# First sums in result banks that stand free, another order at the head, the norm's epsilon carried in its statistics, and 15 unused products ahead of the first weight

### What is the reference?

```python
# L0, for x of (64, 32, 256); H = 1024
attn = softmax(einsum('btd,bTd->btT', x @ Wq, x @ Wk) * V ** -0.5)
attn_out = einsum('btT,bTd->btd', attn, x @ Wv) @ Wp + bp
cms_out = gelu(attn_out @ cW1 + cb1) @ cW2 + cb2 + one_hot(codes, V)[:, None, :]
modifier = gelu(concatenate([attn_out, cms_out], -1) @ mW1 + mb1) @ mW2 + mb2
x = clip(x + cms_out + modifier, 0.0, 1.0)
# L1, L2, L3, each with its own weights, chosen by the batch's role
h = gelu(einsum('bsh,bhk->bsk', x, W_down[role]) + b_down[role][:, None, :])
y = x + einsum('bsk,bkh->bsh', h, W_up[role]) + b_up[role][:, None, :]
mean, var = mean(y), mean(square(y - mean))
x = (y - mean) * rsqrt(var + 1e-5) * gamma[role][:, None, :] + beta[role][:, None, :]
```

### What does the change do?

First sums: the turned input of a window that starts ("S") goes to bank 2 instead of bank 6 for windows from 4 on, and the turned hidden rows of a mixed window ("M") go to bank 3 or 5 instead of 7, with new waits that hand these banks back to the results of the core. VectorE adds the first sum at the end of the window's starting spot instead of at the head of the next. The norm: a third triple (0, 0, 256 x epsilon) stands beside the two that the statistics write, so that their aggregation gives variance plus epsilon and the separate addition falls away; the triples are set by small memsets on VectorE. The head: ScalarE and TensorE do the turning of the second group ("X", 1) ahead of the first scores' exponent and products ("S", 0), VectorE and ScalarE take the first weight chunks in another order, one chunk's load no longer waits for the rows of the second group, and the low half of the attention output waits for one high half at a time. TensorE does 15 products of the identity with itself into bank 5 before it waits for the first weight.

```diff
@@ -140,9 +140,8 @@
                 self.up_bias = sb(f"up_bias{n}", [P, V])
                 self.x = sb(f"window_x{n}", [P, V])
                 self.y = sb(f"window_y{n}", [P, V])
-                self.stats = sb(f"stats{n}", [P, 6])
+                self.stats = sb(f"stats{n}", [P, 9])
                 self.moments = sb(f"moments{n}", [P, 2])
-                self.var = sb(f"var_eps{n}", [P, 1])
                 self.rstd = sb(f"rstd{n}", [P, 1])
                 self.w_in = [sem(f"adapter_w_in{n}_{k}") for k in range(2)]
                 self.rows_in = sem(f"adapter_rows_in{n}")
...
@@ -279,8 +278,8 @@
         base_ready = sem("base_ready")
         mod_summed = sem("mod_summed")
         x1_ready = sem("x1_ready")
-        filled = {b: sem(f"filled{b}") for b in (6, 7)}
-        emptied = {b: sem(f"emptied{b}") for b in (6, 7)}
+        filled = {b: sem(f"filled{b}") for b in (2, 3, 5, 6, 7)}
+        emptied = {b: sem(f"emptied{b}") for b in (2, 3, 5, 6, 7)}
         mixed_in = [sem(f"mixed_in{w}") for w in MIXED]
         stage_in = [sem(f"stage_in{s}") for s in range(STAGES)]
@@ -350,11 +349,18 @@
             return [(w, at // 4 + 1) for w, at in turns(wave, spot) if at % 4 == 3 and 1 <= at // 4 + 1 < LAYERS]
-        def bank_of(kind, w):
-            return {"U": 6, "T": 7, "S": 6, "D": 7, "M": 7}[kind]
+
+
+        def bank_of(kind, w, layer=0):
+            if kind == "S" and w >= SLOTS:
+                return 2
+            if kind == "M":
+                return 3 if w % SLOTS + 4 * layer < HB - 2 else 5
+            return {"U": 6, "T": 7, "S": 6, "D": 7}[kind]
         use, order = {}, {}
         used = {b: 0 for b in filled}
+        used_after = {}
         kinds = {k: 0 for k in "UDMST"}
         for wave in WAVES:
             for spot in range(SPOTS):
@@ -362,10 +368,11 @@
                                        [("M", *d) for d in downs(wave, spot) if d[0] in MIXED] +
                                        [("S", w, 0) for w in starts(wave, spot)] +
                                        [("T", *t) for t in turned(wave, spot)]):
-                    use[kind, w, layer] = used[bank_of(kind, w)]
+                    use[kind, w, layer] = used[bank_of(kind, w, layer)]
                     order[kind, w, layer] = kinds[kind]
-                    used[bank_of(kind, w)] += 1
+                    used[bank_of(kind, w, layer)] += 1
                     kinds[kind] += 1
+            used_after[wave] = dict(used)
         items = sorted((n, w, layer) for (kind, w, layer), n in order.items() if kind == "D")
         def item(w, layer):
@@ -440,6 +447,7 @@
                     if n == EARLY:
                         for t in range(GT):
                             sp.wait_ge(first_rows_in[t], 16)
+                    if n == EARLY + 1:
                         sp.wait_ge(x_in[1], 16 * GT)
                     if n >= STAGES:
                         sp.wait_ge(chunk_lo, n - STAGES + 1)
@@ -619,7 +627,7 @@
                 for w, layer in ups(wave, spot):
                     slot, k = slot_of(w), item(w, layer)
                     pool.wait_ge(slot.var_ready, k + 1)
-                    pool.tensor_tensor(slot.rstd[:, :], slot.var[:, :], minus_half[:, :], ALU.pow)\
+                    pool.tensor_tensor(slot.rstd[:, :], slot.moments[:, 1:2], minus_half[:, :], ALU.pow)\
                         .then_inc(slot.rstd_ready, 1)
             for wave in range(NM):
...
@@ -762,10 +770,10 @@
             first_half("X", 1)
             chunks(1, 2)
             first_half("Y", 0)
+            chunks(2, 3)
             first_half("Y", 1)
-            chunks(2, 3)
+            attention_part("X", 1)
             attention_part("S", 0)
-            attention_part("X", 1)
             chunks(3, 4)
             attention_part("Y", 1)
             attention_part("Z", 0)
@@ -899,8 +907,8 @@
                         ins = dve.transpose(a.pd[quarter(q), :, quarter(q)], a.expd[quarter(q), :, :])
                     ins.then_inc(pd_ready, 1)
                 if stage_name == "B":
-                    dve.wait_ge(at_hi_ready, VB * (g + 1))
                     for vb in range(VB):
+                        dve.wait_ge(at_hi_ready, VB * g + vb + 1)
                         dve.scalar_tensor_tensor(at_lo[:, g % 2, vb, :], a.banks[vb][:, :], bias[:, BP + vb:BP + vb + 1],
                                                  at_hi[:, g % 2, vb, :].bitcast(F32), ALU.add, ALU.subtract)\
                             .then_inc(at_lo_ready, 1)
@@ -949,13 +957,6 @@
                     dve.wait_ge(slot.centred, k + 1)
                     dve.scalar_tensor_tensor(slot.x[:, :], slot.y[:, :], slot.rstd[:, :], slot.rows[:, 1, :],
                                              ALU.mult, ALU.add).then_inc(slot.x_ready, 1)
-                for w in starts(wave, spot - 1):
-                    slot, b = slot_of(w), bank_of("S", w)
-                    dve.wait_ge(slot.rows_in, 16 * row_loads(w, 0))
-                    dve.wait_ge(filled[b], use["S", w, 0] + 1)
-                    if w >= SLOTS:
-                        dve.wait_ge(slot.stored, 16 * (w // SLOTS))
-                    dve.tensor_tensor(slot.x[:, :], bank[b][:, 0:V], slot.up_bias[:, :], ALU.add).then_inc(emptied[b], 1)
                 for w, layer in ups(wave, spot):
                     slot, k = slot_of(w), item(w, layer)
                     dve.wait_ge(filled[6], use["U", w, layer] + 1)
@@ -969,14 +970,26 @@
                 for w, layer in ups(wave, spot):
                     slot, k = slot_of(w), item(w, layer)
                     dve.wait_ge(emptied[6], use["U", w, layer] + 1)
-                    dve.bn_stats(slot.stats[:, :], slot.y[:, :]).then_inc(slot.stats_step, 1)
-                    dve.wait_ge(slot.stats_step, 2 * k + 1)
-                    dve.bn_aggr(slot.moments[:, :], slot.stats[:, :]).then_inc(slot.stats_step, 1)
-                    dve.wait_ge(slot.stats_step, 2 * k + 2)
-                    dve.tensor_scalar(slot.var[:, :], slot.moments[:, 1:2], EPS, None, ALU.add).then_inc(slot.var_ready, 1)
+                    dve.bn_stats(slot.stats[:, 0:6], slot.y[:, :]).then_inc(slot.stats_step, 1)
+                    dve.wait_ge(slot.stats_step, k + 1)
+                    dve.bn_aggr(slot.moments[:, :], slot.stats[:, :]).then_inc(slot.var_ready, 1)
+                    dve.wait_ge(slot.var_ready, k + 1)
                     dve.wait_ge(slot.rows_in, 16 * row_loads(w, layer))
                     dve.scalar_tensor_tensor(slot.y[:, :], slot.y[:, :], slot.moments[:, 0:1], slot.rows[:, 0, :],
                                              ALU.subtract, ALU.mult).then_inc(slot.centred, 1)
+                for w in starts(wave, spot):
+                    slot, b = slot_of(w), bank_of("S", w)
+                    dve.wait_ge(slot.rows_in, 16 * row_loads(w, 0))
+                    dve.wait_ge(filled[b], use["S", w, 0] + 1)
+                    if w >= SLOTS:
+                        dve.wait_ge(slot.stored, 16 * (w // SLOTS))
+                    dve.tensor_tensor(slot.x[:, :], bank[b][:, 0:V], slot.up_bias[:, :], ALU.add).then_inc(emptied[b], 1)
+
+            def eps_sets(tiles):
+
+                for tile in tiles:
+                    dve.memset(tile.stats[:, 6:8], 0.0).then_inc(eps_ready, 1)
+                    dve.memset(tile.stats[:, 8:9], V * EPS).then_inc(eps_ready, 1)
             def last_sum(tail):
                 dve.wait_ge(tail.loaded, 16 * 3)
@@ -985,13 +998,12 @@
             def last_stats(tail, layer):
                 dve.wait_ge(tail.up_done, layer + 1)
-                dve.bn_stats(tail.stats[:, :], tail.sum_bank[:, 0:V]).then_inc(tail.stats_step, 1)
+                dve.bn_stats(tail.stats[:, 0:6], tail.sum_bank[:, 0:V]).then_inc(tail.stats_step, 1)
             def last_centre(tail, layer):
-                dve.wait_ge(tail.stats_step, 2 * layer + 1)
-                dve.bn_aggr(tail.moments[:, :], tail.stats[:, :]).then_inc(tail.stats_step, 1)
-                dve.wait_ge(tail.stats_step, 2 * layer + 2)
-                dve.tensor_scalar(tail.var[:, :], tail.moments[:, 1:2], EPS, None, ALU.add).then_inc(tail.var_ready, 1)
+                dve.wait_ge(tail.stats_step, layer + 1)
+                dve.bn_aggr(tail.moments[:, :], tail.stats[:, :]).then_inc(tail.var_ready, 1)
+                dve.wait_ge(tail.var_ready, layer + 1)
                 dve.scalar_tensor_tensor(tail.y[:, :], tail.sum_bank[:, 0:V], tail.moments[:, 0:1],
                                          tail.rows[:, layer, 0, :], ALU.subtract, ALU.mult).then_inc(tail.centred, 1)
@@ -1002,10 +1014,10 @@
                                          ALU.mult, ALU.add).then_inc(tail.x_ready, 1)
             sorted_roles()
-            dve.wait_ge(first_rows_in[GT - 2], 16)
-            chunks(0, 2)
             sorted_tables()
-            chunks(2, 3)
+
+            dve.wait_ge(half_y_done, 1)
+            chunks(0, 3)
             attention_part("S", 0)
```

(50 more changed lines are left out.)

### What did one profiled run look like?

How to read it: one execution, slowest core, us unless ns; L and a number is a source line. 1 busy time by engine, 2 the same in 40 slices (tenths; PEclk the granted TensorE clock), 3 DMA queues, 4 the chain that set the end, 5 groups by cost and what they waited for, 6 DMA issues and landing times.

```text
span 387.8 us, 6519 instructions
## 1 busy us (share of the span) xinstructions
PE 351.9 (91%) x2206; PEld 279.8 (72%) x2206; DVE 201.2 (52%) x516; ACT 167.2 (43%) x333; POOL 67.9 (18%) x95
## 2 busy tenths in 40 slices
PE   3969999999999899999999979989978999899873
PEld 2746688677776667788676757757868998889752
DVE  5164266322342746564374646544666777663564
ACT  3444685332552454534155444333344444454221
POOL 1710400000030101012310110022312135110311
PEclk9999999999999999999999999999999999999999
DMA  6459990381010231321266982514534445258001
GB/s 208 146 196 319 123 150 7 73 192 36 2 54 0 66 98 56 98 67 41 73 189 181 262 259 70 171 41 147 147 110 126 150 132 161 61 166 320 33 0 30
DMA packets 30660, 46.16 MB, mean 119 GB/s; under 512 B 4889, under 2 KB 15330, under 8 KB 30626
## 3 DMA queue, kind: packets, MB, share of 16 engines
q1 hardware_dynamic: 28834, 41.67, 39.1%
q0 software_dynamic: 1440, 3.93, 3.2%
q10 hardware_dynamic: 352, 0.13, 0.1%
HBM read 43.61 MB, written 4.48 MB: 124 GB/s over the span
## 4 chain that ended last, share of the span: by engine, by line
PE 69%; DVE 14%; ACT 7%; issue 5%; POOL 4%; DMA 1%; DVEq 0%; POOLq 0%; ACTq 0%
PE bank L290 9%; PE bank L292 9%; PE bank L291 9%; PE bank L1215 7%; PE bank L1220 6%; PE bank L1216 6%; PE bank L1145 4%; PE bank L1235 3%; PE bank L1119 3%; PE bank L1256 3%; POOL rstd L622 2%; DVE h_lo L913 2%; ACT h_full L700 2%; ACT h_hi L704 2%; PE bank L1279 2%
## 5 line engine op out<-in xcount | busy, mean ns | idle before, releaser
L700 ACT ACTIVATE h_full<-bank,bias 128x512 f32<-128x512 f32 (+1 forms) x80 | 48.2, 602 | 119.6 <-PE bank L292 107.2
L913 DVE TENSOR_TENSOR h_lo<-h_full,h_hi 128x512 fp32r<-128x512 f32 (+1 forms) x80 | 46.8, 584 | 63.0 <-ACT h_hi L704 58.5
L622 POOL TENSOR_TENSOR rstd<-var_eps,minus_half 128x1 f32<-128x1 f32 x42 | 30.1, 716 | 186.4 <-DVE var_eps L976 186.0
L704 ACT ACTIVATE h_hi<-h_full 128x512 fp32r<-128x512 f32 (+1 forms) x80 | 43.7, 546 | 2.6
L966 DVE TENSOR_TENSOR window_y<-bank,window_x 128x256 f32<-128x256 f32 x42 | 17.8, 423 | 50.0 <-PE bank L1235 38.9
L1215 PE MATMUL bank<-h_hi,m_hi 128*128 128x512 f32 (+1 forms) x80 | 31.1, 398 | 0.7 <-ACT h_hi L704 0.6
L1215 PE MATMUL bank<-h_hi,c_hi 128*128 128x512 f32 (+1 forms) x80 | 31.0, 396 | 0.8 <-ACT h_hi L704 0.6
L290 PE MATMUL bank<-at_hi,c_hi 128*128 128x512 f32 (+1 forms) x80 | 29.6, 370 | 0.7 <-DVE at_lo L904 0.7
L290 PE MATMUL bank<-at_hi,m_hi 128*128 128x512 f32 (+1 forms) x80 | 29.8, 373 | 0.0
L594 POOL DMA_INDIRECT xr<-in_x,row_idx x16 | 16.9, 1056 | 71.9 <-PE bank L1138 60.6
L291 PE MATMUL bank<-at_hi,m_lo 128*128 128x512 f32 (+1 forms) x80 | 28.2, 353 | 0.0
(11 more groups left out here) (188 smaller groups left out, 713.5 us busy)
## 6 DMA issues: line engine op xcount, KB each, us to landing
adapter_w<-packed_w SPq DMA_DIRECT2D x48, 256.5 KB, 3.6
adapter_rows<-packed_rows SPq DMA_DIRECT2D x36, 256.0 KB, 3.5
mixed_w<-packed_w SPq DMA_DIRECT2D x12, 256.5 KB, 5.0
stage<-in_L_cond_mW SPq DMA_DIRECT2D x6, 512.0 KB, 7.1
stage<-in_L_cond_cW SPq DMA_DIRECT2D x4, 512.0 KB, 4.6
last_w<-packed_w SPq DMA_DIRECT2D x2, 769.5 KB, 5.1
up_bias<-in_L_cond_b_up SPq DMA_DIRECT2D x12, 128.0 KB, 6.3
adapter_rows<-packed_rows SPq DMA_DIRECT2D x24, 64.0 KB
```

The source lines that it names most:

```text
L622: pool.tensor_tensor(slot.rstd[:, :], slot.var[:, :], minus_half[:, :], ALU.pow)\
L700: act.activation(h_full[:, n % 2, rows], bank[n % 2][:, rows], ACT.Gelu, bias=bias[:, b:b + 1])\
L704: act.activation(h_hi[:, n % 2, rows], h_full[:, n % 2, rows], ACT.Copy).then_inc(h_hi_ready, 1)
L913: dve.tensor_tensor(h_lo[:, n % 2, rows], h_full[:, n % 2, rows], h_hi[:, n % 2, rows].bitcast(F32), ALU.subtract).then_inc(h_lo_ready, 1)
```

### How long did it take before?

| | |
|---|---|
| time, median of 3 | 390.05 us (388.98 to 391.95) |
| profiled execution, its own time | 389.6 us |
| span of the profile | 387.8 us |
| granted TensorE clock, mean | 0.994 |
| PE busy | 351.9 us (91%), 2206 matmuls |
| DVE busy | 201.2 us (52%) |
| ACT busy | 167.2 us (43%) |
| POOL busy | 67.9 us (18%) |
| chain that ended last, by engine | PE 69%, DVE 14%, ACT 7%, issue 5%, POOL 4%, DMA 1% |

### What was predicted before the run?

The prediction took TensorE to bound the kernel between head and end (351.9 of 387.8 us busy), so its idle time counts, plus the last windows' serial chain. 5.8 + 2.5 + 1.2 + 1.8 = 11.3 us, counted as 10.5: 379.5 us, range 375.5 to 385.0.

### What happened to the run time?

Run time went down by 3.6%.

The kernel after takes 375.85 us (median of 4, 375.12 to 377.15) beside 389.63 us of the kernel before on the same chip: ratio 0.964, 95% interval 0.9602 to 0.9678, or 13.8 us less. The profiled execution of after took 377.15 us, with a span of 375.3 us; that of before had 387.8 us.

A forecast was written before the change was run, and what follows sets the result against it.

The forecast's parts named there:

- First sums: TensorE's six waits for VectorE's first sum to free bank 6, 6.8 us in all: 5.8 us taken as gained.
- Mixed windows: Turning products' 4.0 us wait for mixed windows' hidden rows in bank 7: about 2.5 us back, ScalarE's instructions being the same.
- Norm: Last windows: six norms one behind another, each about 0.21 us shorter without the addition of epsilon, 1.2 us together.
- Head: Fold at the start: unused products warm TensorE (up to 1.4 us), earlier second-group turning cuts a 2.2 us wait; 1.8 us together.
- Uncovered waits: Waits for the hidden blocks and for rows from DMA, uncovered by the change: gain counted as 10.5 us, not 11.3 us.
- The way to a slower kernel: VectorE holds back hidden blocks' low halves by 1.5 us at ten starts: 395 us; chance 0.02 for slower by over 1%.

### Why was the prediction right, and which of its terms were not?

The forecast was 379.5 us, 10.5 us less than before, and 375.85 us was measured, 13.8 us less than the 389.63 us of before on that chip. The direction and the main cause held; the sizes of the terms did not. The result lies only 0.35 us inside the lower end of the range (375.5 to 385.0 us), and the errors of the terms partly cancel: the mixed windows gave more than was taken, the head and the norm less.

**The main cause** is that work of two kinds passed through the same two result banks, and TensorE had to wait for the reader of one before it could write the other. The adapter layers run in windows of 128 rows, woven between the core's products. Each window's first sum (turned input plus bias) shared one bank with the up products, and the turned hidden rows of the two windows of mixed roles shared another. The new banks and the earlier first sum alone, on the otherwise unchanged kernel, took 379.24 us: 10.4 us of the 13.8 us. Of the other 3.4 us, the profiled executions of before and after place 0.84 us in the last windows and 0.75 us in the head; the rest isn't placed. The Trainium skill, "PSUM — Partial Sum Buffer", section "PSUM bank collisions raise a hardware error", says that accesses of two engines to one bank have to be kept apart by semaphores, by bank (or bank and group of 32 partitions) and not by address. The kernels here do so by bank, and the traces show what it costs in waits: 6.8 us for the first sums and 4.0 us for the mixed windows in the kernel before.

**First sums: taken at 5.8 us, measured at 6.2 us.** The forecast was that TensorE's six waits for the first sum (6.8 us) would nearly all come back. With the turned tile back in the shared bank and the sum back at its late place, the kernel took 382.09 us against 375.85 us (5.1 us by the ratios to the kernel before on each chip). In the profiled executions the four half groups with starting windows lost 1.33, 0.33, 3.45 and 1.35 us, 6.5 us together, so the size isn't one of a few disturbed runs. In the groups of 256 rows the up products of starting windows stood 4.01 us apart before and stand 2.50 us apart after: 1.5 us a start, where the recorded idle time was 1.3 us, so the spacing was the better measure. The size also depends on what else is changed: with the norm still long, the banks and the early sum took 7.5 us off the first halves of the second, fourth and fifth groups together, and with the short norm 6.1 us. The forecast gave the two halves of this change no separate worth. With the own bank and the late place the spacing was 2.51 us, so there the bank alone is enough. With the shared bank and the early place it was 3.04 us. In the second group, whose windows keep the shared bank, the early place alone gave 1.3 us (41.52 to 40.19 us for its first half).

**Mixed windows: taken at 2.5 us, and this term was too small.** The step that failed was that ScalarE, which works through the same instructions as before, would take part of the 4.0 us back. With the mixed windows' hidden rows back in the shared bank, the four waits of 1.0 us came back in full, and the kernel took 381.45 us, 5.6 us more than with banks of their own (4.9 us by the ratios). ScalarE was not the limit: in the second half of the third group, at a granted clock of 1.00 in both executions, two of these waits cost 2.04 us (43.36 against 41.32 us), all of their 2.0 us. The remainder over 4.0 us lies in the first half of that group, with a longer wait for a mixed window's weights (2.1 us against 1.0) and a granted clock of 0.50 behind it. That clock fell before the first of the four waits, and it fell in the same way behind DMA waits of 2.2 and 2.8 us in two kernels with banks of their own, so at least its start is no cost of the shared bank.

**Norm: taken at 1.2 us, measured at 0.6 to 0.8 us** in the last windows (21.51 us before, 20.67 us after, 20.77 to 20.93 us in five other executions with the shorter norm). From the start of the aggregation to the start of the power it is 0.28 us instead of 0.47 us, so a norm is shorter by 0.19 us and not by 0.21 us. The step that failed was that six of them stand one behind another. From one power to the next it was 1.97 us and is 1.81 us between the two windows of a layer, but across the products that follow it was 3.02 us and is 2.96 us. A layer of both windows is shorter by 0.22 us (4.99 to 4.77 us), about one norm's share and not two. While the banks were shared the shorter norm did count in the woven part too, where the forecast had no term for it: the spacing of starts was 3.66 us with it and 4.01 us without. The handover gives 0.19 us of that, and GpSimd's power itself about 0.17 us. The median of the 42 powers there is 0.72 us in both kernels that add epsilon separately and 0.55 us in the six that don't; why isn't shown. With the banks free it adds nothing there (18.68 us for the fourth group's first half with it and without).

**Head: taken at 1.8 us, got 0.75 us** in the execution of after, and 0.8 to 1.7 us in the four others with the same head (core's start at 37.46 to 38.31 us, 39.15 us before). The forecast split this between a warmer TensorE, from the 15 unused products, and the earlier turning of the second group. The first part was wrong in two steps. The products were to end before the first weight comes at 5.5 us; they ended at 7.2 us, 0.35 us each, and held the turning of the weights until then. And the warmth was to be passed on. The fold's first eight products did run at about half their former time (1.8 us instead of 3.6 us), but the rows that are turned next arrive by an indirect DMA that no product makes faster: TensorE waited 0.87, 0.85 and 2.24 us for them. The 2.2 us wait for the copy of the second group's turned rows did go, to 0.2 us, but those 2.24 us for the rows themselves came in its place. Without the 15 products the kernel took 375.18 us, the same within its spread, and started the core at 36.44 us instead of 38.40 us; five executions with them started it between 37.46 and 38.40 us. Two things go with them. The second group's rows came at 22.8 to 23.5 us in all five, and at 21.98 us without. And the granted clock fell between 17 and 26 us in four of the five, here in the kernel after (23 to 26 us):

```profile
23.00:26.00 3.00, 2.95 (x72) 2.52 (x72) 0.00 (x0) 0.94 (x2) 0.00 (x0) 0.50 0.66 233
```

where the kernel without the products had 1.00:

```profile
23.00:26.00 3.00, 2.52 (x69) 1.52 (x69) 1.67 (x7) 2.34 (x4) 0.00 (x0) 1.00 0.93 336
```

The 0.50 is the lower level, 1.2 GHz, and it followed 2.24 us of waiting for rows. In another execution with the 15 products TensorE waited 2.37 us for the same rows and the clock stayed at 1.00, so such a wait doesn't always bring it down. The Trainium skill, "TensorE: Matmul & The Clock Gate", Part 1, says that a unit sets TensorE's clock by how busy it has lately been; by that rule, what an early warming gains can be lost again where idle time follows, and this execution agrees, with 1.97 us for the eight turning products at 0.50 against 1.09 us at 1.00. So the gain of the head is that of its order and its waits, whose parts were not taken apart, and the one profiled execution without the products (2.7 us less than before) suggests that it is larger without them. Why the rows came a microsecond later with them was not tried.

**Uncovered waits: 0.8 us taken off.** For waits that the change would uncover the forecast went from 11.3 to 10.5 us. They were real: besides the rows in the head, TensorE now waits 1.0 us for the weights of a mixed window in the kernel after, and 1.1 to 2.8 us in the other profiled executions. With 13.8 us measured, taking this off moved the forecast away from the result.

**The way to a slower kernel**, VectorE held at each start by a tile, its rows or its store, did not come. In the fourth group, the longest wait of TensorE for a low half of a hidden block is 0.24 us before and 0.21 us after.

### What carries over to other kernels?

When TensorE waits for a reader to free a result bank that another kind of work shares, look for a bank that stands idle in that stage before anything else. Here banks 2 and 3 or 5 were free in just the half groups in question, and 10.4 of 13.8 us came from using them and from doing the sum earlier. Measure such a wait by the distance between the same instruction's rows, not by the recorded idle time alone. Warming TensorE ahead of a stretch that waits for DMA gave nothing here that could be measured. And look for the waits that a shorter path uncovers: here those for DMA, up to 2.8 us for one window's weights, are the largest left, and the granted clock fell behind several of them.

### What was not expected of the hardware?

The granted clock moves one execution by more than several of the terms here. The first half of group 1, the same core products in each kernel, took 30.38 us in an execution whose clock was 1.00 from 64 to 72 us, 31.95 us at 0.79 and 33.52 us at 0.59. The fall came within 1 us behind 24 products of a single column in the kernel before (2.6 us) and during them in the kernel after (3.0 us), and TensorE is shown as busy throughout. But in two other executions the same products took 2.6 us and the clock stayed at 1.00, so the cause stays open. Runs of one kernel differ partly by this: the kernel without the unused products took 371.75 us at a mean clock of 0.998, 375.02 and 375.34 us at 0.986, and 378.45 us at 0.985.

The granted clock of the profile reads 1.00 from 8 to 13 us in the kernel before, while the first eight products of the fold took 3.57 us and the next eight, of the same shape, 2.20 us. Behind the 15 unused products the same first eight took 1.83 us, with the column at 1.00 as well. At the head the rows' own spacing told of the rate, and the column didn't.
